# Attention 0 with scores in two 64-row tiles, a ring of three pairs of banks and one wide reciprocal

## The chip, the cores and the metric

One Trainium2 chip, all 8 of its cores, one launch. The metric is the device time in microseconds of the slowest core; lower is better. A core has TensorE (PE: matmuls from SBUF into PSUM), VectorE (DVE), ScalarE (ACT), GpSimd (POOL, which here reads and writes SBUF only) and SyncE (SP, which here only issues DMAs). PSUM has 8 banks of 512 fp32 a partition.

## The reference, cut to what matters

Two layers of attention and mixture-of-experts MLP with adaptive layer norms, on x of 4 x 1024 x 128. The change lies in the attention of layer 0, 16 heads of 64, causal:

```python
qkv = einsum('bsd,dthe->bsthe', h, w_qkv) + b_qkv
scores = einsum('bqhe,bkhe->bhqk', q, k) / sqrt(64)
scores = scores - 1e9 * (1 - causal)
weights = softmax(scores, axis=-1)
answers = einsum('bhqk,bkhe->bqhe', weights, v)
out = einsum('bqhe,hed->bqd', answers, w_out) + b_out
```

## The kernel before, in words

Every core computes layer 0 attention for all four batches (the later expert threshold is taken over tokens of all of them), its own batch first. The function `attention0` runs slots i = -1 to 32. Slot i attends to pair i of heads (32 = 4 batches x 8 pairs of two heads), prepares pair i+1 and closes pair i-1. About 70 to 1060 us of the span are these slots.

Precision comes from splitting: q and k are held as an fp16 part and the fp16 rest ("high" and "low"). A score is high x high + low x high + high x low, and minus the row's maximum (the "shift", divided by 1024, times a row of 1024). In `score(u)` (L1013 to L1018) one head's scores take two matmuls over the full 128 rows: `k_both` (high on one half of the rows, low on the other) against `q_twice` (high on both), and `k_high` against `q_low`, whose unused half of the rows carries 1024 and the shift. On the diagonal a third matmul adds the mask. Building those operands takes copies between partitions, which SyncE issues as 12 DMAs a slot.

`UNITS` lists 12 units (key tile j, query chunk c); a unit has n = 128 to 512 columns, 4608 a head in all, and 8 of the 12 lie on the diagonal. For unit u TensorE computes the scores of both heads into one bank each (`scores`), ScalarE takes the exponential (L1116) into `probs` (or into `total` for u = 0 and 1), TensorE multiplies by v into `o` (L1052, fp32 in two passes, the two heads in 64-column tiles) and GpSimd adds `probs` into `total` (L1217). `STEP_JOBS` puts the other jobs between the units; each takes one of four `spare` banks in turn (`Job`):

- q, k (L919 to L921) and v (L944 to L946): projections of the next pair, 512 columns a job. ScalarE takes the high part of q and k, VectorE the low part (L1254); ScalarE copies v.
- max (L955): high parts only, 64 rows a head, key chunk against query tile. VectorE takes masked row maxima (L1264, with a short read of the accumulator behind each) or plain ones (L1267). 12 (tile, chunk) tasks a slot for each head.
- shift (L964): turns the maxima into rows; ScalarE copies them (L1091).
- sum (L996) of the previous pair: `total` times ones. Each (head, half) goes into a 32-column tile, four of them beside each other in one bank. VectorE transposes the bank (L1282), takes reciprocals of the compact sums in eight instructions of 32x16 (L1290), transposes them back, broadcast (L1295), and multiplies `o` by them (L1300, `normed`).
- out (L1003): `normed` times w_out; VectorE adds the result to x (L1350).
- In some slots background jobs: next batch's layer norm (h), logits, statistics. ScalarE and VectorE also split one part of the MLP's weights in 16 of the slots (L1123, L1361).

Every engine runs its instructions in the order written, so a wait holds back all that stands behind it. The next `values` of unit 0 and 1 overwrite `o`, and so wait for `normed` (L1050).

## Time and profile before

| | us |
|---|---|
| median of 3 runs | 1435.5 |
| lowest, highest | 1433.2, 1528.5 |
| the profiled execution | 1433.3 |
| its span on the slowest core | 1431.4 |
| spans of the eight cores | 1426.1 to 1431.4 |

The profile shows one execution on core 0. Its matmul rows are longer than their share of the engine, as matmuls overlap; the distance from one start to the next is what one costs. VectorE's short instructions overlap a little as well (some 0.08 us).

### The profile page before, as it was taken

How to read it: one execution, taken by the hardware profiler on the slowest of the kernel's cores; microseconds unless marked ns; L12 is line 12 of the kernel's file. 1: busy time of each engine (PE TensorE's matmuls, PEld its weight loads, DVE VectorE, ACT ScalarE, POOL GpSimd, SP SyncE). 2: the span in 40 equal slices, each digit the busy share in tenths (PEclk: the TensorE clock that was granted, in tenths of full speed). 3: DMA queues.
4: the chain of work that ended last, by engine and by line, in shares of the span. 5: the costliest groups of instructions: out<-in, count | busy, mean ns of one | idle time of the engine just before them, and what ended most of it. 6: DMA issues, size and time to landing. Idle time of an engine off the chain costs nothing. (4 is left out here: it accounts for less than half of the span.)

```text
span 1431.4 us, 24435 instructions; the slowest of 8 cores (1426.1 to 1431.4 us)
## 1 busy us (share of the span) xinstructions
PE 1303.5 (91%) x7914; PEld 519.5 (36%) x7914; DVE 1010.7 (71%) x2530; ACT 774.7 (54%) x1508; POOL 829.2 (58%) x884
## 2 busy tenths in 40 slices
PE   2499999999999999999999999999998994699788
PEld 2233344333344433334443333434343431122133
DVE  4667777777777777777767777777636996777245
ACT  2255555655555465555555554555437862277576
POOL 3456666556667555666655666655556861855256
PEclk9799999999999999999999999999998997699979
DMA  7223222233222222211112321111100002111000
GB/s 213 60 68 77 64 52 52 53 72 84 53 53 52 53 53 69 66 45 45 45 46 47 70 62 45 45 46 45 45 1 1 1 1 86 46 32 36 1 1 8
DMA packets 42097, 71.37 MB, mean 50 GB/s; under 512 B 7260, under 2 KB 11612, under 8 KB 41716
## 3 DMA queue, kind: packets, MB, share of 16 engines
q1 hardware_dynamic: 37812, 67.71, 19.3%
q10 hardware_dynamic: 4160, 2.10, 0.6%
q8 instruction: 65, 1.06, 0.3%
q14 instruction: 60, 0.49, 0.1%
HBM read 19.19 MB, written 0.26 MB: 14 GB/s over the span
## 5 line engine op out<-in xcount | busy, mean ns | idle before, releaser
L1217 POOL TENSOR_TENSOR total<-total,probs 128x512 f32<-128x512 f32 (+3 forms) x640 | 582.3, 945 | 397.3 <-PE o L1052 341.2
L1116 ACT ACTIVATE probs<-scores 128x512 f32<-128x512 f32 (+3 forms) x640 | 266.5, 467 | 361.5 <-PE scores L1018 239.3
L1264 DVE CUSTOM_DVE_ANT_0 masked<-spare,consts_sb 128x128 bf16<-128x128 f32 (+3 forms) x512 | 225.1, 487 | 104.2 <-PE spare L955 102.8
L1052 PE MATMUL o<-probs,values 128*64 128x512 f32 (+3 forms) x1280 | 264.0, 491 | 0.0
L1013 PE MATMUL scores<-q_twice,k_both 128*128 128x512 f16 (+3 forms) x768 | 251.5, 332 | 1.9 <-ACTq L1096 0.9
L1015 PE MATMUL scores<-q_low,k_high 128*128 128x512 f16 (+3 forms) x768 | 248.6, 328 | 0.0
L1267 DVE TENSOR_REDUCE maxima<-spare 128x1 f32<-128x512 f32 x256 | 164.7, 685 | 59.1 <-PE spare L955 54.8
L1610 POOL TENSOR_TENSOR hidden_low<-active,hidden_high 128x512 f16<-128x512 f32 x100 | 116.4, 1169 | 37.4 <-ACT hidden_high L1588 30.3
L1013 PEld LDWEIGHTS scores<-q_twice,k_both 128*128 128x128 f16 x768 | 75.2, 98 | 145.1 <-issue 81.0
L955 PE MATMUL spare<-k_pair,q_pair 64*128 64x512 f16 (+3 forms) x768 | 114.5, 333 | 6.7 <-DVE maxima L1267 3.3
L1018 PE MATMUL scores<-mask_kq,identb 128*128 128x128 bf16 x512 | 109.5, 220 | 0.0
L955 PEld LDWEIGHTS spare<-k_pair,q_pair 64*128 64x128 f16 x768 | 31.8, 94 | 173.3 <-issue 155.0
L2107 DVE TENSOR_REDUCE quad_maxima<-wide 128x1 f32<-128x1024 f32 x64 | 75.9, 1220 | 26.2 <-PE wide L1916 26.1
L1052 PEld LDWEIGHTS o<-probs,values 128*64 128x64 f32 x1280 | 63.6, 135 | 70.0 <-issue 60.1
L1091 ACT CAST q_low<-spare 32x512 f16<-32x512 f32 x128 | 73.6, 575 | 27.4 <-PE spare L964 22.8
L1015 PEld LDWEIGHTS scores<-q_low,k_high 128*128 128x128 f16 x768 | 75.7, 99 | 29.2 <-issue 10.5
L1052 PE MATMUL o<-total,values 128*64 128x512 f32 x256 | 70.9, 633 | 13.5 <-DVE normed L1300 13.5
L1596 ACT ACTIVATE active<-hidden,cols 128x512 f32<-128x512 f32 x100 | 68.8, 689 | 24.7 <-PE hidden L1522 19.2
L1986 ACT ACTIVATE probs<-scores 128x512 f32<-128x512 f32 x128 | 69.0, 601 | 21.8 <-PE scores L1961 21.4
L1084 ACT COPY values<-spare 128x512 f32<-128x512 f32 x64 | 37.4, 585 | 66.5 <-PE spare L946 66.5
L1350 DVE SCALAR_TENSOR_TENSOR xT<-spare,mod,xT 128x512 f32<-128x512 f32 x64 | 47.6, 744 | 35.6 <-PE spare L1003 35.4
L1003 PE MATMUL spare<-normed,w_out 128*128 128x512 f32 x128 | 71.0, 638 | 0.5 <-DVE normed L1300 0.5
(304 smaller groups left out, 2160.4 us busy)
## 6 DMA issues: line engine op xcount, KB each, us to landing
q_twice<-q_pair SPq DMA_DIRECT2D x128, 128.0 KB, 2.3
k_both<-k_pair SPq DMA_DIRECT2D x64, 128.0 KB, 2.3
k_high<-k_pair SPq DMA_DIRECT2D x64, 128.0 KB, 2.4
k_both<-k_low_pair SPq DMA_DIRECT2D x64, 128.0 KB, 2.3
q_low<-q_low_pair SPq DMA_DIRECT2D x64, 128.0 KB, 2.3
w_raw<-in_w SPq DMA_DIRECT2D x16, 256.0 KB, 2.9
mlp_raw<-in_up SPq DMA_DIRECT2D x9, 256.0 KB, 2.7
mlp_raw<-in_down SPq DMA_DIRECT2D x9, 256.0 KB, 2.7
```

Source lines behind the costliest of these rows:

```text
L955: ins = pe.matmul(out[:, 0:n], q_pair[ROWS0[s], k * P:(k + 1) * P], k_pair[ROWS0[s], c * CHUNK:c * CHUNK + n], start=True, stop=True)
L1013: pe.matmul(scores[s][:, 0:n], k_both[parity][s][:, j * P:(j + 1) * P], q_twice[parity][s][:, q0:q0 + n], start=True, stop=False)
L1015: ins = pe.matmul(scores[s][:, 0:n], k_high[parity][s][:, j * P:(j + 1) * P], q_low[parity][s][:, q0:q0 + n], start=False, stop=not diagonal)
L1018: ins = pe.matmul(scores[s][:, 0:P], chip.identb[:], chip.mask_kq[:], start=False, stop=True)
L1052: pe.matmul(o_psum[c][64 * s:64 * s + 64, q0 - c * CHUNK:q0 - c * CHUNK + n], v[parity][:, j, s, :], p, start=(j == 0), stop=(u == LAST_UN ...
L1091: ins = nc.scalar.copy(q_low[n_par][s][rows, c * CHUNK:(c + 1) * CHUNK], src[rows, :])
L1116: nc.scalar.activation(out, scores[s][:, 0:n], ACT.Exp, scale=SCALE).then_inc(probs_ready[s], 1)
L1217: nc.gpsimd.tensor_tensor(acc, acc, probs[u % 2][s][:, 0:n], ALU.add).then_inc(added[s], 1)
L1264: nc.vector.tensor_tensor_reduce(masked[job.bank][:, 0:n], src[:, 0:n], const(chip, "mask_strip")[:, CHUNK - n:], 1.0, LOWEST, ALU.add, AL ...
L1267: nc.vector.tensor_reduce(maxima[:, s, c, k:k + 1], src[:, 0:n], AX_X, ALU.max).then_inc(bank_free[job.bank], 1)
L1610: nc.gpsimd.tensor_tensor(low[t % RING][:], active[t % RING][:], high[t % RING][:], ALU.subtract).then_inc(low_ready, 1)
L2107: nc.vector.tensor_reduce(maxima[:, j, k:k + 1], wide[job.bank][:], AX_X, ALU.max).then_inc(wide_free[job.bank], 1)
```

## The change

- Scores: q and k stay in their partitions (head 0 in rows 0 to 63, head 1 in rows 64 to 127). `score` issues, for both heads, matmuls over 64 rows: high x high, low x high, high x low, on the diagonal two that add the mask (64 and 128 columns), and one that adds the shift (`shift_rows`, 1024 in one row of each half). The two heads write the two banks of a pair. The copies by DMA and the padded operands go.
- One ring: `scores` (2 banks) and `spare` (4) become three pairs of banks. Every whole-bank task (score, k, q, v, max, shift, sum, out, background) takes the next pair, after the third task before it has freed it (`turns_of_banks`, `wait_bank`). A task now covers both heads or both halves, so ScalarE's and VectorE's instructions are twice as wide (2 x n) and half as many; max on the diagonal keeps one instruction a head.
- The order of a slot is written out in `ORDER`. `values` are of both heads; the last two units of a pair (`earlier`) run in the next slot. `probs` has a ring of 4.
- Row sums: `sum_ones` has 64 columns, so that a head's sums fill its 64 rows of `o`'s layout; two halves one after the other. VectorE takes one reciprocal of the pair of banks (128x1024) and multiplies. `o` is copied to SBUF first by ScalarE (`o_raw`); the next pair's `values` wait for that copy alone.

```diff
-STEP_JOBS = [
-    [('sum', 0), ('k', 0), ('q', 0), ('k', 1), ('q', 1)],
-    [],
-    [('v', 0)],
-    both(0, 0) + both(1, 0),
-    both(2, 0) + both(4, 0),
-    both(3, 0),
-    both(5, 0) + [('out', 0)],
-    both(6, 0) + both(4, 1),
-    both(7, 0) + both(5, 1),
-    both(6, 1),
-    both(7, 1),
-    [('v', 1), ('out', 1), ('shift', 0), ('shift', 1)],
-]
...
+ORDER = [
+    ("k",), ("q",), ("score", 0), ("earlier", 10), ("earlier", 11), ("score", 1), ("max", 7, 0), ("max", 3, 0), ("values", 0),
+    ("score", 2), ("score", 3), ("max", 5, 1), ("values", 1), ("score", 4), ("max", 7, 1), ("max", 0, 0), ("values", 2), ("sum",),
+    ("values", 3), ("max", 1, 0), ("score", 5), ("score", 6), ("max", 2, 0), ("max", 6, 0), ("values", 4), ("values", 5),
+    ("score", 7), ("max", 4, 0), ("score", 8), ("max", 5, 0), ("values", 6), ("values", 7), ("max", 6, 1), ("score", 9),
+    ("score", 10), ("values", 8), ("values", 9), ("max", 4, 1), ("score", 11), ("v",), ("shift",), ("out",),
 ]
...
+PROBS_RING = 4
...
-BANKS = 4
+BANKS = 3
...
+def turns_of_banks():
+    last = [None] * BANKS
+    frees = [0] * BANKS
+    n = done = 0
+    slots = {}
+    for i in range(-1, BATCH * PAIRS + 1):
+        turns = {}
+        for x in slot_order(i, i >= 1, i < BATCH * PAIRS - 1, 0 <= i < BATCH * PAIRS):
+            if x[0] not in WHOLE_BANKS:
+                continue
+            bank = n % BANKS
+            if x[0] != "score":
+                done += 2 if x[0] == "max" else 1
+            turn = turns[x] = Turn(bank, last[bank], done)
+            if x[0] == "score":
+                turn.exps = NU * i + x[1] + 1
+            else:
+                frees[bank] += freeing(x)
+                turn.frees = frees[bank]
+            last[bank] = turn
+            n += 1
+        slots[i] = turns
+    return slots
...
-        scores = [ctx.enter_context(nc.psum_tensor(f"scores{s}", [P, CHUNK], F32)) for s in range(2)]
-        spare = [ctx.enter_context(nc.psum_tensor(f"spare{k}", [P, CHUNK], F32)) for k in range(BANKS)]
-        o_psum = [ctx.enter_context(nc.psum_tensor(f"o{c}", [P, CHUNK], F32)) for c in range(2)]
+        inverse, normed, o_raw = (sb(name, [P, 2, CHUNK], F32) for name in ("inverse", "normed", "o_raw"))
+        pair_banks = [ctx.enter_context(nc.psum_tensor(f"pair_banks{k}", [P, 2, CHUNK], F32)) for k in range(BANKS)]
+        o_psum = ctx.enter_context(nc.psum_tensor("o", [P, 2, CHUNK], F32))
...
+            def wait_bank(turn):
+                before = turn.before
+                if before is None:
+                    return
+                if before.exps:
+                    pe.wait_ge(probs_ready, before.exps)
+                else:
+                    pe.wait_ge(bank_free[turn.bank], before.frees)
+            def score(i, u, turn):
+                par = i % 2
+                out = pair_banks[turn.bank]
+                j, _, q0, n, diagonal = unit(u)
+                keys, here = slice(j * P, (j + 1) * P), slice(q0, q0 + n)
+                if u == 0:
+                    pe.wait_ge(low_ready, 2 * (i + 1))
+                for s, rows in enumerate(ROWS0):
+                    pe.matmul(out[:, s, 0:n], k_high[par][rows, keys], q_high[par][rows, here], start=True, stop=False)
+                for s, rows in enumerate(ROWS0):
+                    pe.matmul(out[:, s, 0:n], k_low[par][rows, keys], q_high[par][rows, here], start=False, stop=False)
+                for s, rows in enumerate(ROWS0):
+                    pe.matmul(out[:, s, 0:n], k_high[par][rows, keys], q_low[par][rows, here], start=False, stop=False)
+                if diagonal:
+                    for s, rows in enumerate(ROWS0):
+                        first = (chip.identb, chip.mask_kq) if s == 0 else (chip.ident_crossed, chip.mask_crossed)
+                        pe.matmul(out[:, s, 0:DH0], first[0][rows, :], first[1][rows, 0:DH0], start=False, stop=False)
+                    for s, rows in enumerate(ROWS0):
+                        second = (chip.ident_crossed, chip.mask_crossed) if s == 0 else (chip.identb, chip.mask_kq)
+                        pe.matmul(out[:, s, 0:P], second[0][rows, :], second[1][rows, :], start=False, stop=False)
+                if u == 0:
+                    pe.wait_ge(shift_ready, i + 1)
+                for s, rows in enumerate(ROWS0):
+                    pe.matmul(out[:, s, 0:n], chip.shift_rows[rows, :], shift[par][rows, here], start=False, stop=True).then_inc(score_ready, 1)
+            def values(i, u):
+                j, c, q0, n, _ = unit(u)
+                pe.wait_ge(probs_ready, NU * i + u + 1)
+                if u == 0 and i:
+                    pe.wait_ge(o_taken, i)
+                for s in range(2):
+                    pe.matmul(o_psum[DH0 * s:DH0 * (s + 1), c, q0 - c * CHUNK:q0 - c * CHUNK + n], v[i % 2][:, j, s, :], probs_of(i, u)[:, s, :],
+                              start=(j == 0), stop=(u == LAST_UNIT[c])).then_inc(pv_done, 1)
+            def run_job(x, turn, i):
...
                 elif x[0] == "sum":
-                    for s in range(2):
-                        pe.wait_ge(added[s], ADDS * i)
-                    for s in range(2):
-                        for c in range(2):
-                            at = QUARTER * (2 * s + c)
-                            ins = pe.matmul(out[at:at + QUARTER, :], chip.sum_ones[:], total[n_par][s][:, c * CHUNK:(c + 1) * CHUNK],
-                                            start=True, stop=True, tile_position=(0, at))
+                    pe.wait_ge(added, ADDS * i)
+                    for c in range(2):
+                        for s, rows in enumerate(ROWS0):
+                            ins = pe.matmul(out[rows, c, :], chip.sum_ones[:], total[(i - 1) % 2][:, s, c * CHUNK:(c + 1) * CHUNK],
+                                            start=True, stop=True)
                 else:
-                    _, c = x
-                    _, pair = where(i - 1)
-                    pe.wait_ge(normed_ready, 2 * (i - 1) + c + 1)
-                    ins = pe.matmul(out[:], chip.w_out[:, pair, :], normed[c][:], start=True, stop=True)
+                    pe.wait_ge(normed_ready, i)
+                    for c in range(2):
+                        ins = pe.matmul(out[:, c, :], chip.w_out[:, where(i - 1)[1], :], normed[:, c, :], start=True, stop=True)
...
-                def score(u):
-                    j, _, q0, n, diagonal = unit(u)
-                    for s in range(2):
-                        pe.wait_ge(probs_ready[s], NU * i + u)
-                        pe.matmul(scores[s][:, 0:n], k_both[parity][s][:, j * P:(j + 1) * P], q_twice[parity][s][:, q0:q0 + n],
-                                  start=True, stop=False)
-                        ins = pe.matmul(scores[s][:, 0:n], k_high[parity][s][:, j * P:(j + 1) * P], q_low[parity][s][:, q0:q0 + n],
-                                        start=False, stop=not diagonal)
-                        if diagonal:
-                            ins = pe.matmul(scores[s][:, 0:P], chip.identb[:], chip.mask_kq[:], start=False, stop=True)
-                        ins.then_inc(score_ready[s], 1)
-                early = [x for x in steps[0] if x[0] == "sum"]
...
+                    if x[0] == "score":
+                        u = x[1]
+                        before, w = probs_before(i, u)
+                        if u >= 2 and before >= 0:
+                            act.wait_ge(pv_done, 2 * (NU * before + w + 1))
+                            act.wait_ge(added, ADDS * before + w - 1)
+                        act.wait_ge(score_ready, 2 * (NU * i + u + 1))
+                        nc.scalar.activation(probs_of(i, u), src[:, :, 0:unit(u)[3]], ACT.Exp, scale=SCALE).then_inc(probs_ready, 1)
...
+                    elif x == ("earlier", NU - 1):
+                        act.wait_ge(pv_done, 2 * NU * i)
+                        if i > 1:
+                            act.wait_ge(normed_ready, i - 1)
+                        nc.scalar.copy(o_raw[:], o_psum[:]).then_inc(o_taken, 1)
...
-                for s in range(2):
-                    sp.dma_start(k_both[n_par][s][ROWS0[s], :], k_pair[ROWS0[s], :]).then_inc(high_placed, 16)
-                    sp.dma_start(k_high[n_par][s][ROWS0[s], :], k_pair[ROWS0[s], :]).then_inc(high_placed, 16)
-                    for rows in ROWS0:
-                        sp.dma_start(q_twice[n_par][s][rows, :], q_pair[ROWS0[s], :]).then_inc(high_placed, 16)
-                sp.wait_ge(low_ready, HIGHS * (i + 1) + HIGHS)
-                for s in range(2):
-                    sp.dma_start(k_both[n_par][s][OTHER[s], :], k_low_pair[ROWS0[s], :]).then_inc(low_placed, 16)
-                    sp.dma_start(q_low[n_par][s][ROWS0[s], :], q_low_pair[ROWS0[s], :]).then_inc(low_placed, 16)
-            whole(sp, slot)
+            for i in range(W_PARTS):
...
-                    dve.wait_ge(job_ready, job.done)
-                    nc.vector.transpose(turned[:], src[:]).then_inc(bank_free[job.bank], 1)
-                    dve.wait_ge(bank_free[job.bank], job.before + 1)
-                    for c in range(2):
-                        for at in range(0, P, QUARTER):
-                            source = QUARTER * (2 * (at // DH0) + c)
-                            sums = turned[source:source + QUARTER, :].rearrange("p (a b) -> p a b", b=32)[:, :, 0]
-                            ins = nc.vector.reciprocal(compact[c][at:at + QUARTER, :], sums)
-                        ins.then_inc(compact_ready, 1)
-                    for k in range(2):
-                        dve.wait_ge(compact_ready, 2 * (i - 1) + k + 1)
-                        nc.vector.transpose(inverse[k][:], compact[k][:].unsqueeze(2).broadcast_to([P, CHUNK // 32, 32]))\
-                            .then_inc(inverse_ready, 1)
-                    for k in range(2):
-                        dve.wait_ge(inverse_ready, 2 * (i - 1) + k + 1)
-                        nc.vector.tensor_tensor(normed[k][:], o_psum[k][:], inverse[k][:], ALU.mult).then_inc(normed_ready, 1)
+                    dve.wait_ge(job_ready, turn.done)
+                    nc.vector.reciprocal(inverse[:], src[:]).then_inc(free, 1)
+                    dve.wait_ge(free, turn.frees)
+                    dve.wait_ge(o_taken, i)
+                    nc.vector.tensor_tensor(normed[:], o_raw[:], inverse[:], ALU.mult).then_inc(normed_ready, 1)
                 elif x[0] == "h":
                     _, batch, c = x
...
-        chip.sum_ones = keep("sum_ones", [P, QUARTER], F32)
+        chip.sum_ones = keep("sum_ones", [P, DH0], F32)
```

## Rows read from the trace of the kernel before

**Rows 1.** The page, parts 1 and 2: busy shares and forty slices of 35.8 us.
```profile
PE 1303.5 (91%) x7914; PEld 519.5 (36%) x7914; DVE 1010.7 (71%) x2530; ACT 774.7 (54%) x1508; POOL 829.2 (58%) x884
...
PE   2499999999999999999999999999998994699788
...
PEclk9799999999999999999999999999998997699979
```

**Rows 2.** Window: length, busy PE, PEld, DVE, ACT, POOL, granted clock, DMA share, GB/s.
```profile
500.00:700.00 200.00, 197.27 (x1318) 78.53 (x1318) 149.12 (x404) 111.50 (x227) 119.14 (x131) 1.00 0.25 57
```

**Rows 3.** Timeline of TensorE, one slot: start us, length, line, matmul, names, count.
```profile
251.42 1.07 PE L996 MATMUL spare<-total,sum_ones 128*32 128x512 f32 x8
252.42 0.39 PE L1013 MATMUL scores<-q_twice,k_both 128*128 128x512 f16 x1
...
257.34 1.08 PE L1052 MATMUL o<-total,values 128*64 128x512 f32 x4 [0.32 <-DVE normed L1300]
258.35 0.39 PE L1013 MATMUL scores<-q_twice,k_both 128*128 128x512 f16 x1
...
258.80 0.38 PE L1013 MATMUL scores<-q_twice,k_both 128*128 128x512 f16 x1
259.01 0.38 PE L1015 MATMUL scores<-q_low,k_high 128*128 128x512 f16 x1
259.32 1.08 PE L1052 MATMUL o<-total,values 128*64 128x512 f32 x4
...
265.34 0.55 PE L955 MATMUL spare<-k_pair,q_pair 64*128 64x384 f16 x4
265.83 0.34 PE L1013 MATMUL scores<-q_twice,k_both 128*128 128x384 f16 x1
...
281.76 1.07 PE L996 MATMUL spare<-total,sum_ones 128*32 128x512 f32 x8
```

**Rows 4.** All row-sum matmuls: durations ns min/median/max, first and last start.
```profile
L996 PE MATMUL spare<-total,sum_ones x256: 588/593/618, 98.1 to 1056.8; 128*32 128x512 f32 x128
```

**Rows 5.** All sizes of reciprocal, by line, same columns.
```profile
L1450 DVE RECIPROCAL router_stat<-router_stat x1: 178/178/178, 1373.2 to 1373.2; 128x4 f32<-128x4 f32 x1
...
L544 DVE RECIPROCAL ln_compact<-ln_deviation x3: 210/252/252, 1193.5 to 1366.4; 128x16 f32<-128x16 f32 x3
...
L691 DVE RECIPROCAL ln_token_inverse<-ln_token_deviation x1: 353/353/353, 1078.5 to 1078.5; 128x32 f32<-128x32 f32 x1
...
L2071 DVE RECIPROCAL batch_compact<-batch_turned x1: 553/553/553, 1355.8 to 1355.8; 128x64 f32<-128x64 f32 x1
...
L1290 DVE RECIPROCAL compact<-sums_turned x256: 241/244/251, 99.9 to 1060.1; 32x16 f32<-32x16 f32 x128
```

**Rows 6.** A VectorE instruction over 1024 elements a partition from PSUM, same columns.
```profile
L2107 DVE TENSOR_REDUCE quad_maxima<-wide x64: 1204/1224/1226, 1219.7 to 1327.0; 128x1 f32<-128x1024 f32 x64
```

**Rows 7.** Groups by shape in one slot: busy us, mean ns | idle before.
```profile
L1217 POOL TENSOR_TENSOR total<-total,probs 128x512 f32<-128x512 f32 x8 | 10.0, 1272 | 10.5 <-PE o L1052 10.5
...
L1116 ACT ACTIVATE probs<-scores 128x512 f32<-128x512 f32 x8 | 4.3, 594 | 3.3 <-PE scores L1015 3.3
...
L1264 DVE CUSTOM_DVE_ANT_0 masked<-spare,consts_sb 128x512 bf16<-128x512 f32 x4 | 2.6, 689 | 0.2 <-PE spare L955 0.2
...
L1116 ACT ACTIVATE probs<-scores 128x128 f32<-128x128 f32 x4 | 0.9, 274 | 2.1 <-PE scores L1018 2.1
```

**Rows 8.** Timeline of TensorE behind two gaps, then the window behind the second.
```profile
1032.39 1.98 PE L1052 MATMUL o<-total,values 128*64 128x512 f32 x4 [2.48 <-DVE normed L1300]
...
1034.70 0.63 PE L1015 MATMUL scores<-q_low,k_high 128*128 128x512 f16 x1
1035.13 0.64 PE L1013 MATMUL scores<-q_twice,k_both 128*128 128x512 f16 x1
...
1186.11 3.75 PE L484 MATMUL ln_mean<-xT,mean_ones 128*128 128x512 f32 x4 [5.79 <-PEq L1487]
...
1185.00:1190.00 5.00, 3.89 (x5) 1.57 (x6) 1.56 (x4) 0.63 (x1) 0.00 (x0) 0.53 0.56 194
```

More of the change, by code:

```diff
@@ L892, in attention0 @@
         ROWS0 = [slice(DH0 * s, DH0 * (s + 1)) for s in range(2)]
-        OTHER = ROWS0[::-1]
-        SHIFT_AT = [rows.start for rows in OTHER]
         def weights(half, t, pair):
@@ new lines, in values @@
+            def values(i, u):
[3 more added lines that the diff above has]
+                    pe.wait_ge(o_taken, i)
+                for s in range(2):
+                    pe.matmul(o_psum[DH0 * s:DH0 * (s + 1), c, q0 - c * CHUNK:q0 - c * CHUNK + n], v[i % 2][:, j, s, :], probs_of(i, u)[:, s, :],
+                              start=(j == 0), stop=(u == LAST_UNIT[c])).then_inc(pv_done, 1)
+            def run_job(x, turn, i):
+                out = pair_banks[turn.bank]
+                nxt = i + 1
+                batch, pair = where(nxt)
@@ L957, in run_job @@
+                    first.then_inc(job_ready, 1)
                 elif x[0] == "shift":
[L958 removed]
                     pe.wait_ge(minus_ready, nxt + 1)
[L961 to L965 removed]
+                    for k in range(SEQ // P):
+                        ins = pe.matmul(out[:, k // 4, (k % 4) * P:(k % 4 + 1) * P], minus_max[:, k, :], chip.ident16[:], start=True, stop=True)
@@ new lines, in slot @@
+            def slot(i, order, turn):
+                for x in order:
+                    if x[0] in WHOLE_BANKS:
+                        wait_bank(turn[x])
+                    if x[0] == "score":
+                        score(i, x[1], turn[x])
+                    elif x[0] == "values":
+                        values(i, x[1])
+                    elif x[0] == "earlier":
+                        values(i - 1, x[1])
+                    else:
+                        run_job(x, turn[x], i)
+                    if x[0] == "sum" and i == BATCH * PAIRS:
+                        for _ in range(KEEP_WARM):
+                            pe.matmul(pair_banks[(turn[x].bank + 1) % BANKS][:, 1, :], weights(0, 0, 0), h_tokens(chip.h_high, 0, 0, CHUNK), start=True, stop=True)
@@ L1268, in run_job @@
-                    if (s, k, c) == (1, *LAST_MAX):
-                        dve.wait_ge(bank_free[earlier.bank], earlier.before + 1)
-                        dve.wait_ge(bank_free[job.bank], job.before + 1)
+                        for s in range(2):
+                            nc.vector.tensor_tensor_reduce(masked[turn.bank][:, s, 0:n], src[:, s, 0:n], const(chip, "mask_strip")[:, CHUNK - n:], 1.0, LOWEST,
+                                                           ALU.add, ALU.max, maxima[:, s, c, k:k + 1]).then_inc(free, 1)
+                    else:
+                        nc.vector.tensor_reduce(maxima[:, :, c, k:k + 1].rearrange("p s k -> p (s k)"), src[:], AX_X, ALU.max).then_inc(free, 1)
```

397 lines of the change are left out of this document (158 added, 239 removed).

## The prediction

> **What bounds the kernel now.** I read the page's busy shares and slices first [rows 1]: TensorE is 9 tenths or more busy in every slice of attention 0 (from about 70 to 1060 us) at the full clock. The windows of 500 to 900 us repeat it: TensorE 98.6% busy, VectorE 75%, ScalarE 54%, GpSimd 60% [rows 2]. So attention 0 is a chain of TensorE instructions, and the question is what one of its slots (one pair of heads; 31 of them run a "sum") costs on that engine. The timeline gives the length: a slot without background jobs runs from one row-sum matmul (251.42) to the next (281.76), 30.34 us [rows 3]; the starts of all of them give (1056.8 - 98.1) / 31 = 30.9 on average [rows 4].
>
> The same rows price TensorE's work, by the distance between starts, as their printed durations overlap. A full-array matmul of 512 columns takes 0.215. A `values` unit of 512 columns (two heads beside each other, two passes) takes 1.01, of which 512 x 4 / 2400 = 0.853 is columns; the rest is about 0.107 for its passes and 0.05 to 0.1 where the tile shape changes. I take 0.095 for each change, as the last score matmul before a `values` is also 0.09 too long (259.01 to 259.32, 0.31 for 0.215). Two pairs of 64-row matmuls, of 384 and 512 columns, take 0.49 together: 0.373 of columns plus one change. So two 64-row tiles do run at the same time. The one real wait in the slot is 0.32, before the first `values`, for VectorE's `normed` (257.34) [rows 3].
>
> **TensorE's work after the change.** Scores: each unit was 4 full-array matmuls (2 heads x 2), and becomes 4 pairs of 64-row matmuls of the same width, 7.68 us of columns a slot either way. Masks go from 16 x 0.055 = 0.88 to 8 x 0.08 = 0.64. q, k and v (2.59 + 1.33), max (1.92 of columns), out (about 1.95) and shift (about 0.45) keep their columns. Row sums: all four (head, half) fitted side by side in 32-column tiles, one unit of 0.96; in 64-column tiles only two fit, so there are two units, 1.92: +0.96. Changes of tile shape: I count 34 a slot before (12 `values` and 8 groups of max stand alone between full-array work) and 16 after, as scores and max now share a shape and `values` come in twos: -18 x 0.095 = -1.7. Summed: scores 7.68 + 0.64 + 0.17 for starts of units, max 2.09, q, k, v, shift, out 6.3, values 12 x 0.107 + 7.68 = 8.96, sums 1.92, changes 1.5: 29.3 us, against 30.0 of work in the 30.34: 0.7 less, 1.0 with the old wait gone.
>
> **The reciprocal.** Before, VectorE transposed the sums, took eight reciprocals of 32x16, transposed twice and multiplied. Now one reciprocal runs over 128x1024 in PSUM. No row shows that size. The reciprocals that there are take 178 ns for 4 elements a partition, 252 for 16, 353 for 32, 553 for 64 [rows 5]: (553 - 178) / 60 = 6.25 ns each, on one line through all four, where other VectorE instructions take 1.22 us for 1024 [rows 6], 1.0 to 1.2 ns each. Upper value by the line: 0.153 + 1024 x 0.00625 = 6.55 us. Lower value, if the slope belonged to short instructions: 1.2. I take 6.55, since four sizes lie on its line. The Trainium skill says on its page "VectorE: DVE Perf Modes" (section "First, the fixed hardware budget") that Reciprocal is an iterated divide with a repeat count of 8. At the 0.96 GHz of its SKILL page ("Trainium Kernel Development and Optimization", "NeuronCore Architecture") that would be an estimate of 8.3 ns an element and 8.7 us; the rows' 6.25 goes ahead of it.
>
> **Who waits for it.** The ring has three pairs of banks, so a whole-bank task waits until the third task before it is freed. After "sum" come values 3, max (1,0), score 5 and score 6, and score 6 takes the sum's pair, which the reciprocal frees at its end. Walk of a slot from its first matmul, consumers starting 0.2 after their data, exponentials at 0.17 + 0.00083 a column over both heads (1.02 for 2 x 512, from 594 ns for 512 and 274 for 128 [rows 7]): k, q to 2.6; score 0, the two `earlier` units, score 1 to 5.6; 0.1 for q's pair; two max; values 0 at 6.25 (the new copy of `o` on ScalarE ends at 6.0, it takes the place of the old 0.32 wait); scores 2, 3, max, values 1 to 10.3; score 4, two max, values 2 to 12.6; sum to 14.5; values 3 to 15.5; max (1,0), score 5 to 16.4. VectorE is free from 13.3 and starts the reciprocal at 14.7; it ends at 21.3. Score 6 starts at 21.4: **5.0 us of idle TensorE**. Behind the reciprocal stand `normed` (1.2) and max (1,0) on VectorE, done at 23.2, and max (2,0) needs that pair: score 6 is over at 22.3, so 1.0 to 1.1 more. After that I find no further stall: a max of both heads costs VectorE at most 1.3 (2 x 0.65 from 2.6 for four [rows 7], or 1.22 in one [rows 6]), exponentials lie two tasks ahead, and GpSimd's ten additions (about 17 us a slot for both heads together, from 1.27 for 512 [rows 7]) start at 10.5 and lag a ring of four buffers. Slot: 29.3 + 0.1 + 5.0 + 1.1 = 35.5, +5.2.
>
> The rest costs nothing or little: the SBUF copies that SyncE issued (384 DMAs) lay beside TensorE's work and their removal shortens only the lead-in, by up to 2 us; fewer memsets in setup lie beside loads; ScalarE and GpSimd keep idle time. The last sum has nothing beside it: 1.9 + 0.2 + 6.55 + 1.2 against 1.0 + 0.2 + 4.7 + 0.6, +3.4. Bounds for these together -5 to +5; I take +2.
>
> **The clock.** A gap of TensorE of 2.48 us ending at 1032.39 was followed by 1.2 GHz (score matmuls 0.43 apart, not 0.215, at 1034.70 to 1035.13), and one of 5.79 us from 1180.3 by a granted clock of 0.53 in the next 5 us [rows 8]. All five gaps of 4.7 us or more after 1060 did this, with work at 1.2 GHz for 3 to 6 us behind the gap. Here the first 1.9 us of that fall on score 6 and the idle 1.1, so 1 to 4 us of work are stretched: 0.5 to 2 us a slot. Between this and nothing I take 1.0.
>
> **Sum.** The profiled execution took 1433.3 us (span 1431.4), 2.2 below the median of 1435.5. 1433.3 + 31 x 5.2 (161) + 2 + 31 x 1.0 (31) = 1627; I forecast 1628, 13% slower.
>
> **Rivals.**
> (1) The clock stays up, since 5 us of idle stand among 30 of dense work: 1433.3 + 161 + 2 = 1596. For it, slots before show small stalls at full clock; against, the 2.48 us gap.
> (2) Other side: the wide reciprocal runs at the common price, 1.22 us, reading straight from PSUM. The sum's pair is free at 16.0, before TensorE gets to score 6; max (2,0) waits some 0.6 for VectorE; slot 30.0, -0.3, and about 1425, or 1404 if that wait goes too. It decides at a reciprocal of about 1.5 us: below, the 1.0 saved wins, above, the bank loses. The Trainium skill's table on "VectorE: DVE Perf Modes" ("The TRN2 errata") gives VectorE from PSUM 120 cycles plus one an element, by which an estimate would be 1.2 us; that is this rival. Against it are the four sizes, all in SBUF.
> (3) The reciprocal takes a third more, 8.7: stall 7.1, slot +7.3, 1433.3 + 227 + 2 + 31 = 1693.
> (4) The change doesn't do what it says: 64-row pairs that accumulate run one after the other. Then scores add 7.7 a slot and the time is near 1865. Against it is the max row, where such pairs overlap.
>
> **Chances.** Forecast 0.52, (1) 0.22, (2) 0.13, (3) 0.08, (4) 0.03, others 0.02. The forecast's own range is 1605 to 1665 (clock 0.5 to 2 a slot, edges). The range takes in (1) with a 1 us smaller stall and (3): 1550 to 1700; (2) and (4) stay out. A measurement of this kernel tells about 2% (29 us) from no change: slower 0.87, same 0.07 and faster 0.06, both from (2).
>
> **What would show it.** Right: RECIPROCAL of 128x1024 at 6.5 us, x32; TensorE idle about 5 us before score matmuls of n = 512 once a slot, released by that line, and about 1 before a max; the sum matmuls twice as many; PEclk under 1 in most slices; VectorE's share near 70 to 75%, TensorE's near 80%; slots of 35 to 37 us. Wrong: a reciprocal near 1.2 us, or a stall at score 6 under 1 us. If the reciprocal is long and the time is not, something else than the ring decides when score 6 runs; if TensorE's slot without idle is far from 29.3, the price of tile changes is wrong.

## The result, and the profile after

The changed kernel takes 1603.45 us (median of 4 runs, 1602.14 to 1605.41) against 1433.28 of the kernel before in the same comparison (1433.21 to 1435.49): a ratio of 1.1186, 95% interval 1.1172 to 1.1200, slower by 170 us. The forecast was 1628, in a range of 1550 to 1700. The profiled execution took 1602.1, its slowest core 1600.3. (In some runs of these kernels the cores of a die showed a lower clock; those that it made clearly longer are left out of all times and ratios here.)

The page, parts 1, 2 and 5; it answers to [rows 1]:

```profile
PE 1328.4 (83%) x9706; PEld 550.4 (34%) x9706; DVE 1070.2 (67%) x1954; ACT 714.0 (45%) x964; POOL 786.0 (49%) x557
...
PE   2588888888878888888888788888888898579978
...
PEclk9898999999998899999999989999998899689979
...
L956 PE MATMUL pair_banks<-q_high,k_high 64*128 64x512 f16 (+3 forms) x768 | 133.7, 345 | 148.3 <-DVE inverse L1261 148.1
L1261 DVE RECIPROCAL inverse<-pair_banks 128x1024 f32<-128x1024 f32 x32 | 209.9, 6558 | 46.9 <-PE pair_banks L1047 46.9
```

TensorE was busy for 9 tenths or more of every slice of attention 0, and is now busy for 8 in most; its clock shows a 9 or 8 in most slices. The L956 line carries the news: 148.3 us of idle time before the first matmuls of scores, 148.1 of it ended by the reciprocal on L1261. The window answers to [rows 2], where TensorE had 197 of 200 us and clock 1.00; the first row is one gap with what follows it:

```profile
480.00:485.00 5.00, 3.49 (x14) 0.93 (x16) 4.34 (x11) 1.02 (x1) 0.35 (x1) 0.55 0.01 3
...
500.00:700.00 200.00, 169.97 (x1409) 71.26 (x1408) 141.06 (x246) 82.82 (x98) 99.22 (x62) 0.93 0.01 4
```

The reciprocals of all row sums, in the view of [rows 4] and [rows 5]: durations min/median/max, first and last start, then who waited.

```profile
L1261 DVE RECIPROCAL inverse<-pair_banks x32: 6557/6558/6559, 111.3 to 1218.9; 128x1024 f32<-128x1024 f32 x32
...
  PE pair_banks L956: 148.1, 31
```

6558 ns in each of 32; 31 waits of 4.8 on average. The new order puts the sum in the middle of a slot, so the first sum starts later than before (109.3 for 98.1) and the last interval between sums is short (17.9 for 29.9). The mean of the other 30 intervals is the length of a slot: **30.95 us before, 36.32 after, +5.4**. Of the 30.95 some 0.45 was idle time of TensorE; these are its waits in the kernel before, between 300 and 1000 us (in total, times, longest):

```profile
PE o L1052 <- DVE normed L1300: 8.4, 22, 1.0
PE spare L964 <- DVE centred L1328: 1.9, 6, 0.3
```

One slot on TensorE, which answers to [rows 3] (start, length, line, matmul, tiles, count, and in brackets the idle time and what ended it):

```profile
472.85 1.94 PE L1047 MATMUL pair_banks<-total,sum_ones 128*64 128x512 f32 x8
474.62 1.03 PE L982 MATMUL o<-probs,values 128*64 128x512 f32 x4
475.58 0.28 PE L1011 MATMUL pair_banks<-k_high,q_high 64*128 64x256 f16 x2
475.70 0.33 PE L956 MATMUL pair_banks<-q_high,k_high 64*128 64x384 f16 x2
...
476.27 0.33 PE L972 MATMUL pair_banks<-shift,shift_rows 64*128 64x384 f16 x2
481.45 0.61 PE L956 MATMUL pair_banks<-q_high,k_high 64*128 64x512 f16 x2 [4.86 <-DVE inverse L1261]
481.85 0.63 PE L958 MATMUL pair_banks<-q_high,k_low 64*128 64x512 f16 x2
...
483.40 0.93 PE L1011 MATMUL pair_banks<-k_high,q_high 64*128 64x384 f16 x4
484.25 3.23 PE L982 MATMUL o<-probs,values 128*64 128x512 f32 x8
487.42 0.28 PE L956 MATMUL pair_banks<-q_high,k_high 64*128 64x256 f16 x2
...
501.44 0.87 PE L982 MATMUL o<-probs,values 128*64 128x128 f32 x8
502.24 0.39 PE L956 MATMUL pair_banks<-q_high,k_high 64*128 64x512 f16 x2
```

and VectorE beside it:

```profile
474.83 6.56 DVE L1261 RECIPROCAL inverse<-pair_banks 128x1024 f32<-128x1024 f32 x1 [1.20 <-PE pair_banks L1047]
481.43 1.23 DVE L1266 TENSOR_TENSOR normed<-o_raw,inverse 128x1024 f32<-128x1024 f32 x1
482.57 0.42 DVE L1245 CUSTOM_DVE_ANT_0 masked<-pair_banks,consts_sb 128x256 bf16<-128x256 f32 x1
```

The sum's four pairs of matmuls end with the start of `values` 3 at 474.62; the reciprocal runs from 474.83 to 481.39. Max (1,0) and score 5 are over at 476.6, and score 6 starts at 481.45, 0.06 after the reciprocal. Then its matmuls stand 0.40 to 0.43 apart where [rows 3] has 0.21: 1.2 GHz behind the gap, as in [rows 8]. VectorE goes on to the product (1.23) and only then to max (1,0) at 482.57, which frees the pair for max (2,0), at 483.40; `values` 4 and 5 after it take 3.17 us (484.25 to 487.42) at the low clock. From 487.42 on the clock is full again. The trace shows one such stretch in each slot.

### The profile page after: what moved, and what is told of

It is laid out like the page before. It is cut to its first block and busy times, and to the rows that moved or that the text cites. A ratio compares the mean times of both kernels' runs of the same rounds, so it can differ in the third digit from the quotient of the medians.

```text
span 1600.3 us, 25073 instructions; the slowest of 8 cores (1598.0 to 1600.3 us)
## 1 busy us (share of the span) xinstructions
PE 1328.4 (83%) x9706; PEld 550.4 (34%) x9706; DVE 1070.2 (67%) x1954; ACT 714.0 (45%) x964; POOL 786.0 (49%) x557
## 5 line engine op out<-in xcount | busy, mean ns | idle before, releaser
L1199 POOL TENSOR_TENSOR total<-total,probs 128x1024 f32<-128x1024 f32 (+2 forms) x320 | 549.7, 1718 | 577.5 <-ACT probs L1090 523.7
L1090 ACT ACTIVATE probs<-pair_banks 128x1024 f32<-128x1024 f32 (+2 forms) x320 | 241.2, 769 | 580.4 <-PE pair_banks L972 569.2
L1245 DVE CUSTOM_DVE_ANT_0 masked<-pair_banks,consts_sb 128x256 bf16<-128x256 f32 (+3 forms) x512 | 227.5, 487 | 123.2 <-PE pair_banks L1011 123.2
L956 PE MATMUL pair_banks<-q_high,k_high 64*128 64x512 f16 (+3 forms) x768 | 133.7, 345 | 148.3 <-DVE inverse L1261 148.1
L1261 DVE RECIPROCAL inverse<-pair_banks 128x1024 f32<-128x1024 f32 x32 | 209.9, 6558 | 46.9 <-PE pair_banks L1047 46.9
L1248 DVE TENSOR_REDUCE maxima<-pair_banks 128x2 f32<-128x1024 f32 x128 | 153.7, 1222 | 72.1 <-PE pair_banks L1011 71.9
L1011 PE MATMUL pair_banks<-k_high,q_high 64*128 64x512 f16 (+3 forms) x768 | 124.7, 365 | 10.4 <-DVE maxima L1245 3.5
L972 PE MATMUL pair_banks<-shift,shift_rows 64*128 64x512 f16 (+3 forms) x768 | 133.1, 343 | 0.0
L960 PE MATMUL pair_banks<-q_low,k_high 64*128 64x512 f16 (+3 forms) x768 | 133.1, 343 | 0.0
L958 PE MATMUL pair_banks<-q_high,k_low 64*128 64x512 f16 (+3 forms) x768 | 133.0, 343 | 0.0
L956 PEld LDWEIGHTS pair_banks<-q_high,k_high 64*128 64x128 f16 x768 | 37.6, 94 | 268.2 <-DVE inverse L1261 157.1
```

What stands on the lines that cost most here:

```text
L956: pe.matmul(out[:, s, 0:n], k_high[par][rows, keys], q_high[par][rows, here], start=True, stop=False)
L958: pe.matmul(out[:, s, 0:n], k_low[par][rows, keys], q_high[par][rows, here], start=False, stop=False)
L960: pe.matmul(out[:, s, 0:n], k_high[par][rows, keys], q_low[par][rows, here], start=False, stop=False)
L972: pe.matmul(out[:, s, 0:n], chip.shift_rows[rows, :], shift[par][rows, here], start=False, stop=True).then_inc(score_ready, 1)
L1011: first, ins = (pe.matmul(out[:, s, 0:n], q_high[par][rows, k * P:(k + 1) * P], k_high[par][rows, c * CHUNK:c * CHUNK + n], start=True, st ...
L1090: nc.scalar.activation(probs_of(i, u), src[:, :, 0:unit(u)[3]], ACT.Exp, scale=SCALE).then_inc(probs_ready, 1)
```

## The experiments

Theory A, as in the prediction: a slot's loss is the reciprocal's length, which TensorE waits out because its pair of banks isn't free, then VectorE's late max (1,0), and a lower clock behind the gap. Rivals: B, the 64-row score pairs, the two sum units and the ring of three cost TensorE time on their own; C, the bank alone is the cause, so that freeing it is enough; D, the amount of VectorE's work costs, not its standing in one piece; the prediction's rival (1), that the clock costs nothing of its own; and, from the first experiment on, E: VectorE and GpSimd get in each other's way. Each edit is against the changed kernel unless said.

**1. e1_cheap: the reciprocal at the common price.** A scaling stands in the reciprocal's place, so the output isn't divided by the row sums.

```diff
-                    nc.vector.reciprocal(inverse[:], src[:]).then_inc(free, 1)
+                    nc.vector.tensor_scalar(inverse[:], src[:], 2.0 ** -14, None, ALU.mult).then_inc(free, 1)
```

> In place of the wide reciprocal stands a multiplication by a constant over the same 128x1024 from PSUM to SBUF, so the attention's output is not divided by the row sums; all else is as after. Theory A (the 6.56 us instruction holds the bank and VectorE's queue, and the rest of the change is a gain): the gap of 4.86 us goes, nothing of 3 us takes its place, slots come down from 36.3 to about 29.9, and the time is 1400 to 1425 us, below the kernel before. Theory B (64-row score pairs, two sum units and the ring of three cost TensorE time on their own): it stays above 1434.

Measured: 1472.0 us, ratio 1.0276 (1.0246 to 1.0306). That is 131 us less than the changed kernel, but still slower than before: A's 1400 to 1425 was missed, and by the number alone it is B that has it right here (above 1434). Experiments 7 and 8 decide against B. The gap before score 6 is gone, and another stands before max (2,0) (waits of TensorE between 300 and 1000 us: in total, times, longest):

```profile
PE pair_banks L1011 <- DVE maxima L1245: 52.8, 22, 2.8
```

VectorE's timeline in one slot, and GpSimd's in the same stretch, show why:

```profile
462.87 1.22 DVE L1261 TENSOR_SCALAR inverse<-pair_banks 128x1024 f32<-128x1024 f32 x1 [1.20 <-PE pair_banks L1047]
464.13 3.43 DVE L1266 TENSOR_TENSOR normed<-o_raw,inverse 128x1024 f32<-128x1024 f32 x1
467.48 0.41 DVE L1245 CUSTOM_DVE_ANT_0 masked<-pair_banks,consts_sb 128x256 bf16<-128x256 f32 x1
```

```profile
461.24 2.36 POOL L1199 TENSOR_TENSOR total<-total,probs 128x1024 f32<-128x1024 f32 x1
463.56 0.61 POOL L1148 TENSOR_TENSOR tokens<-tokens,token_inverse 128x256 f32<-128x256 f32 x1
464.13 5.09 POOL L1199 TENSOR_TENSOR total<-total,probs 128x1024 f32<-128x1024 f32 x2
```

The product `normed <- o_raw, inverse` takes 3.43 us here and 2.98 in the median of 32, against 1.23 in the changed kernel. GpSimd is in its additions (two from 464.13, the first over at 466.47). It is the same in the whole run: in 31 of the 32 slots the product starts while an addition runs, and ends 1.08 to 1.09 us after that addition does; the 32nd has no addition beside it and takes 1.22. The addition behind it pays as well: it has 128x768 elements and takes 2.67 us, where additions of that size take 1.82 in e8 (experiment 8):

```profile
L1200 POOL TENSOR_TENSOR total<-total,probs 128x768 f32<-128x768 f32 x46 | 83.6, 1818 | 3.4
```

In the changed kernel GpSimd has run out of work by the time the product starts, since TensorE has stood still for 5 us: it is busy for 0.35 us of 480 to 485, in the window above. This makes theory E: a product of two SBUF operands waits for GpSimd's running addition.

**2. e2_from_sbuf: free the bank, keep the reciprocal.** VectorE copies the sums to SBUF (1.22 us) and takes the same reciprocal from there.

```diff
-                    nc.vector.reciprocal(inverse[:], src[:]).then_inc(free, 1)
+                    nc.vector.tensor_copy(sums[:], src[:]).then_inc(free, 1)
                     dve.wait_ge(free, turn.frees)
+                    nc.vector.reciprocal(inverse[:], sums[:]).then_inc(inverse_ready, 1)
+                    dve.wait_ge(inverse_ready, i)
```

> VectorE first copies the sums to SBUF (about 1.2 us), which frees the pair of banks, and takes the same wide reciprocal from there. If the held bank alone makes the stall (theory C), score 6 runs about 5 us earlier and the slot loses 5 us: about 1450. If VectorE's queue is as much a cause (theory A): score 6 finds its pair, but max (2,0) waits for the pair of max (1,0), which stands behind copy, reciprocal and product, about 7 us; the slot is 1 us longer than after, minus nothing, and the time about 1603 + 31 = 1635, between 1600 and 1650. The reciprocal from SBUF takes 6.55 by the line of the short ones.

Measured: 1657.88 and 1674.24 in two runs, ratio 1.1624 (1.1488 to 1.1760), longer than even A had it (1600 to 1650). The waits:

```profile
PE pair_banks L1012 <- DVE maxima L1246: 127.8, 18, 7.6
```

Score 6 no longer waits; max (2,0) waits 7.1 us instead, for a max (1,0) that stands behind copy, reciprocal and product in VectorE's queue. A had priced that wait at about 7 us but took it for 1 us more than the changed kernel's; that kernel has 4.86 and, by e3 below, 0.91, so that it is 1.3 more. The faster run is 54 us above the changed kernel, 1.8 a slot, and the rest is put down to the clock behind a longer gap (0.90 between 300 and 1000 us on core 0, for 0.92); that share is an estimate. C falls: bank and queue are two doors to the same 6.5 us, and opening one moves the wait to the next task. The reciprocal takes 6553 ns from SBUF as well, so PSUM is not what makes it long.

**3. e3_warm: TensorE kept busy in the gap.** Sixteen matmuls of 512 columns whose results nobody reads fill the wait.

```diff
                         score(i, x[1], turn[x])
+                        if x[1] == 5 and i >= 1:
+                            pe.wait_ge(probs_ready, NU * i + 6)
+                            for _ in range(16):
+                                pe.matmul(pair_banks[turn[x].bank][:, 1, :], weights(0, 0, 0), h_tokens(chip.h_high, 0, 0, CHUNK), start=True, stop=True)
```

> As after, but TensorE fills the gap before score 6 with 16 idle matmuls of 512 columns into the pair of score 5, which has been read (3.5 us of work that nobody uses). Theory A with the clock as a cost of its own: the granted clock stays 1.0 in the slots, values 4 and 5 run at full speed, the wait of max (2,0) of about 1 us shows up again, and the time falls by 1.2 us (0.6 to 1.8) a slot, to 1565 (1547 to 1585). If the clock costs nothing here: 1600 to 1605. If the fill itself is in the way: above 1603.

Measured: 1560.5, ratio 1.0888 (1.0863 to 1.0913), as expected: with more work on the busiest engine the kernel is 43 us faster than the changed one. Rival (1) falls. The granted clock is 1.00 throughout 300 to 1000 us, and what is left of the stall behind score 6 stands bare:

```profile
PE pair_banks L1011 <- DVE maxima L1250: 18.2, 20, 0.9
```

0.91 us before max (2,0). So the clock alone costs 43 / 31 = 1.4 us a slot.

**4. e4_compact: the sums of before, in the changed order.** The sums go to 32-column tiles again, and VectorE transposes, takes eight reciprocals of 32x16, transposes back and multiplies, all at the sum's place.

```diff
-                    nc.vector.reciprocal(inverse[:], src[:]).then_inc(free, 1)
+                    nc.vector.transpose(turned[:], src[:, 0, :]).then_inc(free, 1)
...
+                            ins = nc.vector.reciprocal(compact[at:at + QUARTER, c, :], sums)
...
+                        nc.vector.transpose(inverse[:, c, :], compact[:, c, :].unsqueeze(2).broadcast_to([P, CHUNK // 32, 32]))\
```

> Only the row sums as in the kernel before: 32-column tiles in one unit, a transposition that frees the pair, eight reciprocals of 32x16, two transpositions back, in the same place of the order. TensorE's work is 0.96 us a slot less than after. Theory A: score 6 finds its pair, but VectorE is busy for about 0.7 + 2.0 + 1.3 + 1.2 = 5.2 us from the sum on and max (1,0) stands behind it, so max (2,0) waits about 3.5 us; slot 32, clock loss up to 0.5, time 1455 to 1500. Theory C (bank alone): no stall, about 1375. Theory B (the shapes of the scores cost): over 1500.

Measured: 1557.5, ratio 1.0860 (1.0835 to 1.0885), longer than A's 1455 to 1500 and again where B had it (over 1500). TensorE's waits and the product:

```profile
PE pair_banks L1014 <- DVE maxima L1249: 96.4, 20, 5.0
```

```profile
L1283 DVE TENSOR_TENSOR normed<-o_raw,inverse x32: 1225/2784/2868, 114.4 to 1181.3; 128x1024 f32<-128x1024 f32 x32
```

4.8 us before max (2,0), and a product of 2784 ns, not 1225: E again. Two slots between 300 and 1000 us show it within the one run. There the running addition is nearly over when the product starts, and the wait is the 3.5 us that A had forecast, where it is 4.96 in the others:

```profile
568.37 1.26 DVE L1283 TENSOR_TENSOR normed<-o_raw,inverse 128x1024 f32<-128x1024 f32 x1
570.37 0.93 PE L1014 MATMUL pair_banks<-k_high,q_high 64*128 64x384 f16 x4 [3.44 <-DVE maxima L1249]
```

Eight short reciprocals are cheaper than the wide one, but in this place VectorE's work between sum and max (1,0) is still some 6.8 us (0.7 + 2.0 + 1.3 + 2.8).

**5 and 6. e5_wide_spread and e6_compact_spread: the same work in pieces.** e5 copies the sums and puts eight reciprocals of 128x128 behind eight tasks; e6 does the compact form of e4 in four pieces behind max (1,0), (2,0), (6,0) and (4,0), with the product on VectorE after (5,0).

```diff
                     if x in turn and x[0] != "score":
                         run_job(x, turn[x], i)
+                    for at, piece in PIECES:
+                        if i >= 1 and x == (at if at in order else ("sum",)):
+                            piece(i)
```

> The wide reciprocal stays, all 6.4 us of it, but the sums are first copied to SBUF and the reciprocal is taken in eight pieces of 128 columns (about 0.95 us each), one behind each of eight tasks of VectorE. If what costs is its being in one piece ahead of the maxima (theory A): no gap of 5 us is left, waits of up to 1 us at the maxima, VectorE busy for some 28 of 30 us a slot; 1430 to 1480, far below 1603. If the amount of VectorE work is what costs (theory D), the time stays above 1550. The product of two SBUF operands may again take 2.8 us instead of 1.2 beside GpSimd's additions.

> The compact row sums of e4 with their VectorE instructions spread behind five maxima. Theory A: no instruction of VectorE but the product holds up a pair of banks; the product (two SBUF operands) waits for GpSimd and takes about 2.8 us, so one gap of 1 to 2 us a slot is left; slot about 30, time 1400 to 1440, 120 us or more below e4. Theory B: above 1500.

Measured: e5 1494.7 (1486.5 to 1502.3), ratio 1.0428 (1.0371 to 1.0485); e6 1495.0, ratio 1.0435 (1.0410 to 1.0460). Spreading takes away 109 us of the changed kernel's 1603 with no reciprocal made cheaper (e5: eight of 943 ns are 7.5 us a slot), which A wants: what costs is the block, not the sum of VectorE's time, and D, which had e5 above 1550, falls. Both stay above their ranges, by 15 and 55 us. e5 still waits 1.2 us a slot for the product before out, and for maxima:

```profile
PE pair_banks L1054 <- DVE normed L1328: 23.3, 19, 1.5
PE pair_banks L957 <- DVE maxima L1249: 23.1, 34, 0.7
```

In e6 the product, behind max (5,0), takes 2733 ns in the median. Max (6,1) stands behind it on VectorE, and max (4,1) on TensorE waits for that one's pair:

```profile
316.11 0.29 PE L1014 MATMUL pair_banks<-k_high,q_high 64*128 64x128 f16 x2 [2.12 <-DVE maxima L1249]
```

**7. e7_pool_product: as e6, the product on GpSimd** between its additions 7 and 8, where VectorE can't meet it.

```diff
                     nc.gpsimd.tensor_tensor(acc, acc, probs_of(i, u), ALU.add).then_inc(added, 1)
+                    if u == 7 and i >= 1:
+                        norm_o()
```

> As e6, but GpSimd takes the product (2.35 us, between its additions for u = 7 and 8), so that VectorE has no instruction of two wide SBUF operands in the middle of the slot. If the wait of such instructions for GpSimd is what is left of the cost (theory E): no gap over 0.7 us in a slot but the short ones at its start, slot about 28.9, time 1365 to 1395, faster than both kernels by 3 to 5%. If GpSimd becomes the bound: exponentials wait for its additions, 1400 or more.

Measured: 1409.28 (1408.40 to 1410.52), ratio 0.9834 (0.9818 to 0.9850): 1.7% faster than before (little, but the interval is clear of 1), 194 us faster than the changed kernel, 14 above its expected range. It keeps the score pairs and the ring of three, has one sum unit, and is below the kernel before: against B. The clock is 1.00 from 300 to 1000 us. GpSimd's product, and TensorE's largest wait:

```profile
L1196 POOL TENSOR_TENSOR normed<-o_raw,inverse x32: 2338/2358/2363, 122.7 to 1035.3; 128x1024 f32<-128x1024 f32 x32
```

```profile
PE pair_banks L959 <- DVE maxima L1263: 26.4, 47, 0.7
```

Of a slot of 30.0 us some 1.4 are still short waits for maxima and shifts.

**8. e8_psum_operand: no reciprocal, and a product that reads one operand from PSUM.** As e1, but the product takes the raw sums from their bank and `o_raw` from SBUF (the output isn't divided); the scaled copy is still made, and nothing reads it.

```diff
-                    nc.vector.tensor_tensor(normed[:], o_raw[:], inverse[:], ALU.mult).then_inc(normed_ready, 1)
+                    nc.vector.tensor_tensor(normed[:], src[:], o_raw[:], ALU.mult).then_inc(free, 1)
```

> As e1 (no division by the row sums), but the product reads its second operand from the sums in PSUM and not from the scaled copy in SBUF; the scaled copy is still made. The pair of banks is held 1.2 us longer. Theory E (two SBUF operands make VectorE wait for GpSimd's addition): the product takes 1.2 us in place of 3.0 to 3.4, max (2,0) comes 2 us earlier, and 1 to 1.5 us a slot go: 1425 to 1445, against 1473 of e1. If the slow product has another cause: 1465 to 1490.

Measured: ratio 0.9756 (0.9732 to 0.9780), that is 1397.4 in the profiled run, under the expected 1425 to 1445. All 32 products:

```profile
L1267 DVE TENSOR_TENSOR normed<-pair_banks,o_raw x32: 1224/1224/1225, 109.5 to 1021.1; 128x1024 f32<-128x1024 f32 x32
...
  PE pair_banks L957: 23.4, 30
```

1224 ns, or 1225, with GpSimd's additions going on beside them. One operand in PSUM is all that differs from e1 in that instruction: this shows E. The bank is held 1.2 us longer than in e1, and that costs 0.78 us before score 6 in each slot, the only gap left. A slot is 29.85 us. Against e1 some 74 us go, more than expected: 50 are the wait (2.4 us to 0.78, 31 times), and the rest is put down to the clock, which fell behind 11 of e1's 22 gaps between 300 and 1000 us and behind none here. With the 64-row pairs, both sum units and the ring of three in place the kernel is 2.4% faster than before, so B is out; and against this run, not e1, the long reciprocal costs 206 us.

**9. e9_half: the dose.** As e8, with a reciprocal over 512 of the 1024 sums (3.36 us) in place of the scaling (1.22); the product still takes the raw sums, so nothing is divided.

> As e8 (product from PSUM, no lock), but the first instruction is a reciprocal of 512 of the 1024 sums (3.35 us by the line) in place of the scaled copy of 1.23; the other half is left undone and the product doesn't use either. The pair is held 2.1 us longer. Theory A: the gap before score 6 goes from 0.78 to 2.9 us, one for one with the hold, the slot from 29.4 to about 31.6 and the time from 1397 to 1462, or up to 1480 if the clock falls behind a gap of 2.9 us. If the ring had slack left for it: under 1440.

Measured: 1513.29, ratio 1.0588 (1.0519 to 1.0657), above the expected 1480.

```profile
PE pair_banks L957 <- DVE normed L1267: 61.2, 21, 2.9
```

The gap grew from 0.78 to 2.91, 2.13 us for a reciprocal 3.36 - 1.22 = 2.14 longer: **once VectorE is late, each microsecond of it is a microsecond of TensorE**. That gives 31 x 2.13 = 66 us; the other 50 are the clock, which falls behind a gap of 2.9 in most slots (17 of 21; 32 us lost between 300 and 1000 us, 1.5 a slot) and behind one of 0.78 in none there. The expectation had taken that for less.

**10 and 11. e10_one_input and e11_short_first: the last small waits of e7.** There the join of the last maxima, an instruction with two SBUF inputs of 8 elements, takes 1458 ns in the median where its shortest is 167. e10 joins them by a reduction over one input and splits the scaling behind them in two; e11 also swaps max (0,0) and (7,0) in the order.

> As e7, but the last maxima (key chunks 0 and 1) are joined by a TENSOR_REDUCE with one SBUF input in place of a TENSOR_TENSOR with two of 128x8, which takes 1.46 us (median) in e7 and 0.17 at its shortest. Theory E (only instructions with two SBUF operands wait for GpSimd): it takes about 0.2 us, the wait of TensorE before the shift matmuls (0.3 to 0.5 us a slot) goes, and the time falls by 5 to 15 us, to 1395 to 1404. If one-input instructions wait as well: 1409, no change.

> As e10, with max (0,0) and max (7,0) changed over in the order, so that VectorE's first task behind q's low part takes 0.4 us and not 1.2, and score 3 no longer waits for its pair (about 0.6 us a slot in e7). Theory A (the ring waits for VectorE's oldest task): 0.3 to 0.6 us a slot, 10 to 18 us less than e10, 1380 to 1392. If the wait only moves to score 5 or the sum, nothing changes against e10.

Measured: e10 ratio 0.9850 (0.9759 to 0.9940), e11 0.9843 (0.9813 to 0.9872); neither can be told from e7's 0.9834. The join in e10 does take 171 ns, but the first part of the scaling, put right behind it, now has the wait:

```profile
L1271 DVE TENSOR_SCALAR minus_max<-maxima x32: 175/1380/1403, 69.9 to 994.4; 128x8 f16<-128x8 f32 x32
```

175 ns at best, 1380 in the median, with one SBUF input and an SBUF output. So the wait for GpSimd is not a matter of two inputs alone, and moving it one instruction on saved nothing. In e11 the 0.7 us waits of score matmuls stayed (25.7 us in 45, for 27.1 in 47 in e10).

## Why the prediction came out as it did

The time was forecast 25 us too long (1628 for 1603). By its own steps:

- **The reciprocal** was sized from four short ones [rows 5] at 6.55 us and took 6.558. The estimate from the Trainium skill's repeat count of 8 ("VectorE: DVE Perf Modes", "First, the fixed hardware budget"), 8.7 us, is not what this chip does: (6558 - 553) / (1024 - 64) = 6.26 ns an element. Rival (3) falls with it.
- **The stall at score 6**: 5.0 forecast, 4.86 measured, at that matmul and with that releaser. e9 and e2 show both halves of the reason, the bank and the queue behind it.
- **Max (2,0)**: 1.0 to 1.1 forecast; e3, where the clock is full, shows 0.91.
- **The clock**: 1.0 a slot forecast, 1.4 shown by e3. Rival (1), no loss, falls. With the wait before it the two were forecast at 2.1 and came to 2.3. The parts add up: 29.1 of work (below) + 4.9 + 2.3 is the slot of 36.3.
- **TensorE's work** is the term that was mis-sized, and it makes up most of the miss (a slot was to grow by 6.2 and grew by 5.4; 31 x 0.8 = 25). The forecast took 0.7 off a slot's work. Measured: e8 has a slot of 29.85 with 0.78 idle, so 29.1 of work; before it is 30.95 with 0.45 idle, 30.5. That is 1.4 less, not 0.7, and 0.7 x 31 = 22 us. The smaller stall and the longer clock loss nearly cancel. What was wrong is the fixed 0.107 per `values` unit and per sum unit, carried over from [rows 3], where each unit stood alone. Two in a row pay it about once: the sum's two units take 474.62 - 472.85 = 1.77 where 1.92 was put; a pair of `values` with 384 columns takes 502.24 - 501.44 = 0.80, which is 0.64 of columns and 0.16 for all the rest, where two times 0.107 and a change of shape had been 0.31. Four pairs of `values` (units 4 and 5, 6 and 7, 8 and 9, 10 and 11) at 0.15 each and the sum's 0.15 are 0.75 a slot, which is the 0.7 that was missing. The 16 changes of shape were counted right, but units 0 to 3 do not come "in twos": 0 and 1 stand alone, and 2, the sum's two units and 3 follow each other.
- **Score matmuls in 64-row pairs overlap**: 475.70 to 476.27 holds three pairs of 384 columns and the masks. Rival (4) falls.
- **The ends**, +2: the spans differ by 1600.3 - 1431.4 = 168.9, of which 31 slots of 5.38 are 166.8, so +2.1 is left over. That the forecast was +2 is partly luck: its terms for the last sum and the start were not measured one by one.
- **Rival (2)**, a cheap reciprocal giving 1404 to 1425, was priced wrongly, though it wasn't the case here. e1 puts just that price in and gives 1472. The wait of a product for GpSimd was in none of the prediction's steps, and the kernel before had hidden it: its product read `o` from PSUM and took 662 ns for 512 (below). The change copies `o` to SBUF first, and so opens this wait, which the long reciprocal then covers. Only with the operand in PSUM (e8) is the rival's 1404 near: 1397.

```profile
L1300 DVE TENSOR_TENSOR normed<-o,inverse x64: 650/662/675, 103.3 to 1062.2; 128x512 f32<-128x512 f32 x64
```

What the change is worth without its reciprocal is e8's 2.4%: scores in pairs of row tiles, fewer changes of tile shape, `o` off the path. Which of these brings how much wasn't measured, and e8 leaves the division out. e7 keeps it and gets 1.7%.

## What to carry to other kernels

Price an instruction that grows from 16 to 1024 elements by the slope through its short forms, not by what other instructions of the engine cost: a reciprocal is about five times as dear an element. Then ask two questions of the buffer that it holds and of the queue behind it, since freeing one of them only moves the wait (e2), and a long instruction cut into pieces among the tasks that need the engine costs far less than in one block (e5). Before putting two SBUF operands under a VectorE instruction, look at what GpSimd runs at that moment.

## What the runs showed of the hardware

- **VectorE waits for GpSimd, a whole instruction long.** The same product of 128x1024 takes 1224 ns with one operand in PSUM (e8, all 32) or with GpSimd idle, and 2784 to 2982 in the median while GpSimd adds (e4, e1), up to 3428. In e1, e4 and e6 it ends 1.07 to 1.12 us after the running addition in 31 of 32 slots. The Trainium skill has this on "SBUF — State Buffer", section "Who interferes with whom": a VectorE instruction with two SBUF inputs and a GpSimd instruction that reads SBUF share one port, and the one that comes second blocks until the first is over. The traces agree: in e1 the product begins with the addition at 464.13 and ends 1.08 us after it, and the next addition is held up in its turn (2.67 us for 1.82). e10's scaling with one SBUF input, 175 to 1403 ns, fits the same section's other case, that a scaling can enter a mode with two ports and then contends as well; the trace shows the length, not the mode.
- **Idle time of TensorE is paid twice.** Between 300 and 1000 us the gaps of 4.9 us (after) were all followed by 1.2 GHz, those of 2.9 (e9) in 17 slots of 21, e1's 2.4 in 11 of 22 and e6's 2.1 in part of the slots; those of 0.8 (e8) and 0.7 (e7) never. Filling most of the gap with useless matmuls gave back 43 us (e3). The clock fell in the kernel before without a gap, too: from 495.8 to 499.2 us it was 0.50, behind 2 us of sixteen matmuls of 8 columns, in which the engine counts as busy.

```profile
494.09 2.04 PE L986 MATMUL spare<-gate_centred,xT 128*128 128x8 f32 x16
495.80:499.20 3.40, 3.40 (x26) 2.58 (x26) 1.02 (x3) 0.77 (x2) 1.40 (x2) 0.50 0.00 0
```

- **Matmuls that follow each other in one tile shape pay the fixed part once**, 0.16 us for a pair of `values`, where a single one among other shapes pays about that much itself.
